# A second router, its expert weighting and its down products moved within a software-pipelined trip

### What is the reference?

```python
x = x + tanh(g_xattn[0]) * _L0_xattn_ref(_layernorm(x), ctx, ctx, ...)   # 16 heads, cosine attention
x = x + tanh(g_ffn[0])   * _L0_ffn_ref(_layernorm(x), ...)               # top 2 of 8 experts, and a shared one
x = x + tanh(g_xattn[1]) * _L1_xattn_ref(_layernorm(x), ctx, ctx, mask, ...)  # 16 heads, softmax
x = x + tanh(g_ffn[1])   * _L1_ffn_ref(_layernorm(x), ...)               # this one holds the second router

def _L1_ffn_ref(hidden_states, gate_w, correction_bias, Wg, Wu, Wd, Wg_s, Wu_s, Wd_s):
    scores = jax.nn.sigmoid(x @ gate_w.T)
    scores_c = scores + correction_bias
    grp = scores_c.reshape(N, NG, E // NG)                  # 4 groups of 2
    group_scores = jnp.sum(jax.lax.top_k(grp, 2)[0], axis=-1)
    ...                                                     # the best 2 groups, so 4 of 8 experts
    topk_w = topk_w / (jnp.sum(topk_w, axis=-1, keepdims=True) + 1e-20) * SCALE
    cw = jnp.sum(jax.nn.one_hot(topk_idx, E) * topk_w[..., None], axis=1)
    y = jnp.einsum('eni,eih->enh', jax.nn.silu(g) * u, Wd)
    routed = jnp.einsum('enh,ne->nh', y, cw)
    return routed + _mlp(x, Wg_s, Wu_s, Wd_s)
```

### Which lines change?

VectorE's routing moves from steps 7 to 14 to steps 15 to 19, and the turning of its weights from step 16 to step 20. The down products on PE and their two sums on VectorE move from steps 21 and 22 to the end of the trip, behind the last value products and the normalisation. GpSimd's weighing now comes behind its gather of expert rows instead of ahead of it. As x3 is overwritten at step 23, GpSimd first copies it to `xo` (as an addition of zeros), with a semaphore of its own, and both sums add to `xo`.

```diff
-CW_AT = 16
-DOWN_AT = {21: (0, 1, 2), 22: (3, 4)}
+CW_AT = 20
+DOWNS = (0, 1, 2), (3, 4)
...
     if tail:
         d += [("V", 5), ("S", 0), ("S", 1), ("V", 6), ("V", 7)]
+    if front:
+        d += [("Y", units[-1]) for units in DOWNS]
...
+            def copy_sum(at):
+
+                pool.wait_ge(out_written, at("out", 16))
+                pool.tensor_tensor(xo[:], x3[:], zeros[:].unsqueeze(1).broadcast_to([128, NB, D]), ALU.add).then_inc(xo_ready, 1)
+
             def p_c(g, at):
...
                 if front(at):
+                    copy_sum(at)
+                if tail(at):
+                    gather(at.latest("H"))
+                if front(at):
                     for u in range(1, U1):
                         weigh(at, u)
-                if tail(at):
-                    gather(at.latest("H"))
                 p_ln(at, 6)
...
             def p_fx(g, at):
                 pool.wait_ge(y_loaded, at("y_in"))
+                copy_sum(at)
                 for u in range(1, U1):
                     weigh(at, u)
...
 # add_units, on VectorE
-                if u == 2:
-                    dve.wait_ge(out_written, at("out", 16))
-                nc.vector.tensor_tensor(xo[:], y, (x3 if u == 2 else xo)[:], ALU.add).then_inc(d_done, 1)
+                nc.vector.tensor_tensor(xo[:], y, xo[:], ALU.add).then_inc(d_done, 1)
...
 # v_c, on VectorE
-                        if s == 7:
+                        if s == 15:
                             router1(at)
-                        if s == 8:
+                        if s == 16:
                             router1_groups(at)
-                        if s in (10, 11, 13, 14):
-                            router1_experts(at, (10, 11, 13, 14).index(s))
+                        if s in (17, 18, 19):
+                            router1_experts(at, s - 17)
+                        if s == 19:
+                            router1_experts(at, 3)
...
-                    if front(at) and s in DOWN_AT:
-                        add_units(at, DOWN_AT[s][-1])
                     if s == 23:
                         dve.wait_ge(out_written, 16)
+                        if front(at):
+                            dve.wait_ge(xo_ready, at("xo", 1))
                         residual(at, x2, x3, M_JOBS[at.stage()] - 1)
...
                 finish_norm(at, x3, xn["F1"], 6, xn3_ready)
+                if front(at):
+                    dve.wait_ge(xo_ready, at("xo", 1))
+                    for units in DOWNS:
+                        add_units(at, units[-1])
...
 # t_c, on TensorE
-                    if front(at) and s in DOWN_AT:
-                        units_down(at, DOWN_AT[s])
...
                     for j in (2 * NB - 2, 2 * NB - 1):
                         values(at, d_job(at, "V", j), (wv_hi, wv_lo), j)
+                if front(at):
+                    for units in DOWNS:
+                        units_down(at, units)
```

More of the change, by code:

```diff
@@ L87, in woven_jobs @@
             d += [("V", j) for j in V_AT.get(s, ())]
-        if front and s in DOWN_AT:
-            d += [("Y", DOWN_AT[s][-1])]
     if tail:
         d += [("V", 5), ("S", 0), ("S", 1), ("V", 6), ("V", 7)]
+    if front:
+        d += [("Y", units[-1]) for units in DOWNS]
     return {name: k for k, name in enumerate(a)}, {name: k for k, name in enumerate(d)}
@@ L126 @@
     "CF": LN1 | {"xn3": NB, "rmax": BLK, "exp": BLK, "rsum": BLK, "pnorm": BLK, "hi": 2, "lo": 2, "mask": 2, "xb": 1},
-    "FX": {"lo": 1, "gate1": 1, "route1": 20, "tanh1": U1, "cw_out": 16, "cw_in": 32, "weighed": U1 - 1, "out": 16},
+    "FX": {"lo": 1, "gate1": 1, "route1": 20, "tanh1": U1, "cw_out": 16, "cw_in": 32, "weighed": U1 - 1, "out": 16, "xo": 1},
 }
@@ L486, in flamingo_kernel @@
         route, gate_ready, route1, gate1_ready = sem("route"), sem("gate_ready"), sem("route1"), sem("gate1_ready")
+        xo_ready = sem("xo_ready")
         tanh1_ready = sem("tanh1_ready")
```

### Where does the old version spend its time?

How to read it: one execution, slowest core, us unless ns; L and a number is a source line. 1 busy time by engine, 2 the same in 40 slices (tenths; PEclk the granted TensorE clock), 3 DMA queues, 4 the chain that set the end, 5 groups by cost and what they waited for, 6 DMA issues and landing times.

```text
span 2817.6 us, 59004 instructions
## 1 busy us (share of the span) xinstructions
PE 2299.7 (82%) x17770; PEld 1876.5 (67%) x17770; DVE 1813.5 (64%) x4077; ACT 1544.9 (55%) x4488; POOL 1160.0 (41%) x1359
## 2 busy tenths in 40 slices
PE   4688887787888888599958988888988888988886
PEld 3566666666666666489946776666776666776674
DVE  4577777777777777433346667766667766666762
ACT  4466565655656665133346556655656655656660
POOL 3144444444444444222254444344444344444331
PEclk9899999989989989799979998898999889998997
DMA  3533333333434433368720110111111101110111
GB/s 98 144 105 105 105 106 109 112 104 109 114 103 114 109 108 109 101 198 228 230 59 19 35 36 25 28 27 37 33 37 25 31 22 37 33 37 26 30 12 38
DMA packets 326350, 221.13 MB, mean 78 GB/s; under 512 B 31328, under 2 KB 303776, under 8 KB 326304
## 3 DMA queue, kind: packets, MB, share of 16 engines
q1 hardware_dynamic: 311936, 174.14, 22.4%
q0 software_dynamic: 14368, 46.42, 6.0%
HBM read 189.80 MB, written 34.22 MB: 80 GB/s over the span
## 4 chain that ended last, share of the span: by engine, by line
PE 40%; issue 23%; DVE 20%; POOL 8%; ACT 5%; DMA 1%; SPq 1%; DVEq 1%; POOLq 0%; ACTq 0%
POOL xs L820 4%; PE PD L1773 4%; PE PM L1752 4%; DVE er L1301 4%; PE PD L1880 4%; PE PD L1743 3%; PE PA L1899 3%; PE PA L1670 3%; PE PA L1674 2%; POOL rst L759 2%; PE PD L2023 2%; PE PA L2037 2%; PE PD L2037 2%; PE PA L1671 2%; DVE xn_F L1155 2%
## 5 line engine op out<-in xcount | busy, mean ns | idle before, releaser
L903 POOL TENSOR_TENSOR er<-er,rrc 128x480 f32<-128x480 f32 x256 | 261.6, 1022 | 531.1 <-DVE rrc L1359 531.1
L1046 ACT ACTIVATE er<-er,nmx 128x120 f32<-128x120 f32 x1024 | 391.9, 388 | 93.4 <-DVE nmx L1305 92.4
L1000 ACT ACTIVATE er<-er,zk 120x128 f32<-120x128 f32 x1024 | 308.3, 391 | 177.8 <-DMA er<-scratch 177.5
L1743 PE MATMUL PD<-pT_hid,v_sb 120*64 120x128 f32 x3840 | 271.2, 287 | 22.1 <-ACT pT_hid L1053 16.6
L1743 PEld LDWEIGHTS PD<-pT_hid,v_sb 120*64 120x64 f32 x3840 | 215.7, 142 | 53.5 <-ACT pT_hid L1053 15.0
L1773 PE MATMUL PD<-kT,qT 64*128 64x120 f32 x1024 | 171.5, 316 | 86.9 <-DVE oT L1345 79.2
L1773 PEld LDWEIGHTS PD<-kT,qT 64*128 64x128 f32 x1024 | 145.7, 217 | 126.5 <-DVE oT L1345 86.2
L1301 DVE TENSOR_TENSOR er<-PD,mask_sum 128x480 f32<-128x480 f32 x256 | 165.8, 648 | 81.3 <-PE PD L1774 72.3
L1053 ACT ACTIVATE pT_hid<-PA 120x512 f32<-120x512 f32 x256 | 150.7, 589 | 91.0 <-PE PA L1899 90.9
L1046 ACT ACTIVATION_READ_ACCUMULATOR er<-er,nmx 128x1 f32 x1024 | 198.3, 194 | 0.0
L1752 PE MATMUL PM<-wout_sb,oT 128*128 128x128 f32 x1024 | 145.9, 289 | 63.0 <-DVE oT L1263 62.4
(11 more groups left out here) (316 smaller groups left out, 6466.8 us busy)
## 6 DMA issues: line engine op xcount, KB each, us to landing
er<-scratch SPq DMA_DIRECT2D x256, 240.0 KB, 5.4
ab<-scratch SPq DMA_DIRECT2D x256, 128.0 KB
ws<-w_all POOLq DMA_DIRECT2D x74, 384.0 KB, 3.6
ws<-cw_rows SPq DMA_DIRECT2D x64, 256.0 KB, 4.4
xs_in<-xs SPq DMA_DIRECT2D x75, 128.0 KB, 3.3
ys<-ys_sb SPq DMA_DIRECT2D x74, 128.0 KB, 2.4
x_in<-x_kept SPq DMA_DIRECT2D x17, 256.0 KB, 2.7
x_in<-x SPq DMA_DIRECT2D x16, 256.0 KB
```

The costliest lines, as they stand in the source:

```text
L903: pool.tensor_tensor(blk, blk, rrc[:, n % RING, :].unsqueeze(2).broadcast_to([128, HB, SC]), ALU.mult).then_inc(pnorm, 1)
L1000: last = nc.scalar.activation(row, row, ACT.Tanh, bias=zk[:, head:head + 1])
L1046: last = nc.scalar.activation(row, row, ACT.Exp, bias=nmx[:, n % RING, i:i + 1], scale=-1.0, accum_out=rsm[:, n % RING, i:i + 1])
L1743: last = pe.matmul(dst[64 * (i % 2):64 * (i % 2) + 64, (i // 2) * S:(i // 2 + 1) * S], v_sb[:, b, h * DH:(h + 1) * DH], pT[:, (2 * k + i % ...
```

### How long did it take before?

| what | value |
| --- | --- |
| median of 3 runs (lowest to highest) | 2825.18 us (2819.23 to 2827.49) |
| the profiled execution | 2819.15 us, span 2817.6 us |
| PE busy | 2299.7 us, 82% |
| DVE (VectorE) busy | 1813.5 us, 64% |
| ACT (ScalarE) busy | 1544.9 us, 55% |
| POOL (GpSimd) busy | 1160.0 us, 41% |
| chain that ended last, by engine | PE 40%, issue 23%, DVE 20%, POOL 8%, ACT 5% |

### Did it help?

The edit saved 5.0% of the run time.

The changed kernel takes 2682.58 us (2675.53 to 2684.04, 4 runs) against 2822.2 us before (4 runs): ratio 0.950, interval 0.948 to 0.952, 140 us less. The forecast was 2760 us, between 2710 and 2812 us: the direction was right, the size was not.

What follows compares the result with a forecast made beforehand. VectorE was taken to bound a trip to step 15, TensorE from step 17; 6.5 + 6.0 - 3.5 - 4.5 + 0.5 = 5.0 us over 14 trips, less about 5 us lost elsewhere, gave 2760 us (2710 to 2812).

Steps and rivals of the forecast that it cites:

- less work for VectorE up to step 15: Up to step 15 VectorE bounds the trip; the change takes about 10 us of routing out, 6.5 us expected back.
- About 10 us of routing a trip lie on VectorE's chain.: Up to step 15: opening operations 3.17 us, two dearest comparisons 2.04 us, with smaller ones an estimated 10 us a trip.
- ScalarE and TensorE have nearly as much work, so 6.5 us come back: In the stretch VectorE bounds, these engines' own work lets only 6.5 of the 10 us removed come back.
- The opening and the group ranking, about 5 us, delay the first projection; charge 3.5.: Steps 15 and 16: they stand ahead of the inputs' low parts; TensorE covers little, so 3.5 us a trip is lost.
- 6.0 us of down products leave the stretch that TensorE bounds.: From step 17 on TensorE sets the time; moving the down products out gains 6.0 us a trip.
- At the end of the trip 4.5 us come back, less 0.5 for the clock.: Seam: next scores wait behind 6.0 us of down products, 1.5 us idle covered: 4.5 us lost, clock may return 0.5.
- The trip without projections loses 5 us.: That trip gets about 5 us longer, since the weights' way through memory comes late there.
- Weighing and copy fit into GpSimd's idle time.: GpSimd's weighing and copy should fit into the idle time behind its gather.
- The sum a trip: Gains 6.5 + 6.0, less 3.5 and 4.5, plus 0.5, give 5.0 us a trip, 70 us over 14 trips.

### Why the prediction missed

The main cause of the gain of 140 us is that VectorE is no longer held up at steps 7 and 8 of a trip, where the routing's small instructions waited for GpSimd and TensorE stood idle behind them. The opening of the routing, three instructions (scale and shift, bias, group sums) with 0.53 us of work, shows it alone: put back to step 7 in the changed kernel it took 3.2 us and cost 67 us, 4.66 us a trip. Three other small instructions at that place, which GpSimd did not stretch, cost 0.1 us a trip, and six reductions that held VectorE for 3.4 us without waiting for GpSimd cost 4.4 us a trip. So it is the time for which VectorE is held there that costs, and in the kernel before most of that time was waiting for GpSimd.

The whole gain can be split by three kernels. With everything of the change but the routing's move the kernel took 2785 us, 37 us below before. With the routing between steps 9 and 13, still ahead of step 15 but where no instruction of GpSimd held it up, it took 2695 us, 90 us less again. With the routing at steps 15 to 19, as changed, it took 2683 us, another 13 us. So two thirds of the gain came with places clear of GpSimd, a quarter with the down products and what goes with them, and a tenth with what the prediction was built on, less work for VectorE up to step 15. The places clear of GpSimd are also later ones, so some of the 90 us may belong to that; no run parts the two.

The Trainium skill, "SBUF — State Buffer", section "SBUF: two separate sides", says that VectorE and GpSimd share one pair of ports. An instruction of GpSimd locks it for its whole length, and so does one of VectorE that has two SBUF inputs or runs in a 2-port mode; the other has to wait. The trace agrees for the two of the opening that have two inputs from SBUF, which end 0.04 to 0.06 us behind GpSimd's, and for the reductions, which ran at 0.57 us beside GpSimd; for the first of the opening, which has one tensor input, it agrees if that one ran in such a mode, which no run here shows.

Point by point, by the pieces of a trip: the stretch from the first to the last swish product (steps 5 to 15), step 16, the projections' steps up to the residual (step 23), and the seam from there to the next trip.

- "About 10 us of routing a trip lie on VectorE's chain." The trace before has 9.9 us. But I read busy time as work. 3.9 us of it was waiting inside the instruction for GpSimd, and the same twenty instructions take 6.0 us where they stand now. A length of 1.02 us for 32 elements a partition, beside 0.20 to 0.22 us for comparisons of 64 elements in the same trip, was there to be questioned.
- "ScalarE and TensorE have nearly as much work, so 6.5 us come back" in the stretch. This is the step that failed: 9.53 us came back, 42 us more over 14 trips. TensorE was not close behind by its own work. While VectorE was held by the opening and the group ranking it stood idle for 4.94 us in a row in each of these trips, and its clock fell (0.61 in one window of 6 us, 1.18 us of them busy). With VectorE held for 3.4 us by other instructions at step 7 the trip became 4.4 us longer, so time given back to VectorE there can return more than itself. After the change TensorE is busy for all of two windows of 6 us in the later part of the stretch, at a clock of 1.00.
- "The opening and the group ranking, about 5 us, delay the first projection; charge 3.5." Step 16 grew by 2.40 us on VectorE, but the wait named was not there. The two take 2.0 us at the new place, not 5. The first projection waits for a copy of ScalarE, 0.79 us; for the inputs' low part, which opening and ranking do delay, TensorE stands 0.56 us at a later product. With both put behind the low parts the first projection came no earlier, TensorE stood 0.66 us for the routing's end instead, and the kernel took the same time, 2683 us. The first projection starts 3.55 us behind the last swish product, 1.80 before; what makes up the rest of that was not isolated.
- "6.0 us of down products leave the stretch that TensorE bounds." The projections' steps became 6.19 us shorter; right.
- "At the end of the trip 4.5 us come back, less 0.5 for the clock." 4.05 us were measured. The sum is right, its terms are not: TensorE stood there for 2.2 us a trip before, where I had 1.5, and not at all after, and this covers what I had put down to the clock.
- "The trip without projections loses 5 us." It gained 9.4 us. Its own stretch between the swish products fell from 31.9 to 24.7 us, a gain that I had counted only for the other trips.
- "Weighing and copy fit into GpSimd's idle time." Nearly: in one trip of the profile the last product ended at 2118.3 us, where the row statistics for GpSimd's next work had been ready since 2116.1 us, so it came 2 us late; the seam measured no more than was charged.

The sum a trip came to 5.0 us where 9.34 us were measured. Of the 4.3 us missing, 3.0 are the stretch, where nearly all of VectorE's 9.9 us came back, and 1.1 step 16, where the charge was worked out from lengths that had GpSimd's time in them. The trip without projections is a further 14 us.

### What carries over to other kernels?

Before a busy time is moved in a sum, compare it with the same operation elsewhere or with its size: an instruction that is far longer than its size asks for, and ends just behind one of another engine, is likely to have that engine's time in it, and loses it, or gains it, at a new place. In this kernel small additions and scalings of VectorE from SBUF to SBUF did best away from the release of GpSimd's work, behind instructions that read PSUM (0.53 us for the opening there, 3.2 us right behind the release). And where a stalled engine idles TensorE for long, the stall can cost more than its length, by the clock at which TensorE comes back: 3.4 us of hold cost 4.4 us here. Not every hold does: with 2.0 us of routing in one place, at step 9, where nothing of it waited for GpSimd, TensorE's clock stayed at 1.00 and that part of the trip grew by 1.7 us.

### What did the runs show of the hardware?

- A scale-and-shift of 128x32 and additions with 32 and 16 elements a partition took 0.17 to 0.19 us alone and 0.92 to 1.20 us beside GpSimd's element-wise instructions, ending 0.04 to 0.06 us behind them. A scaling of 128x4 took 0.17 us alone and 0.98 us beside them. Reciprocals of 128x4 and reductions of 128x480 beside the same instructions kept their lengths (six reductions in 3.42 us).
- Holding VectorE for 3.4 us with reductions at one step of a trip cost 4.4 us of the trip, and holding it for 3.2 us with the stretched opening 4.66 us; in both TensorE's granted clock fell after it (to between 0.57 and 0.85 in the six microseconds that followed, trip by trip; 1.00 in the same six microseconds without the hold).
- A move out of one such meeting can lead into another: the scaling of the mask, 128x480, took 0.38 us before and 1.48 us in the 14 trips after, beside GpSimd's added copy, while the addition behind it fell from 1.32 to 0.66 us.
